# Division and output projection of a mixer taken into the last twenty tiles of an edge loop, and a softmax maximum found by halving

## The edit

Two edits in DVE's program, one changed wait in ACT's, and a new layout of four buffers. The instructions of PE, ACT, POOL and SP and their order stay.

First, `project()` becomes a list of 20 steps, and tile t of the second edge loop, for t from 64 to 83, does step t - 64 after its `weigh(t)`: steps 0 to 2 the reciprocal and the five divisions, 3 and 4 the low parts of the half weights, 5 to 9 the low parts of the five transposed tiles, 10 to 19 the ten bias additions.

Second, the maximum over a layer-1 chunk: four `tensor_tensor` maxima that halve 4992 of the 5000 numbers down to 312 (all eight heads at once, in the buffer `tree`), a copy of the last 8 numbers, one reduction over 320, and one negation. For chunk 0 it runs ahead of everything; ACT's exps of chunk 0 then wait for the whole chunk and not for pairs of heads. For the others its parts stand at h = 1 to 4. `tree` lies over `neg`, so DVE waits once for the DMA that reads `neg` (`filled[1]`).

```diff
+PROJ_STEPS = 5 + 3 * T
+PROJ_FROM = ET - PROJ_STEPS
+TREE = N // 2
...
                 def exps(u):
                     c, h = divmod(u, H)
-                    if l == 1:
+                    if h == 0:
                         act.wait_ge(max_ready[l], c + 1)
-                    elif c == 0:
-                        act.wait_ge(max_ready[l], h // 2 + 1)
-                    elif h == 0:
-                        act.wait_ge(max_ready[l], H // 2 + c)
...
                     weigh(t)
+                    if t >= PROJ_FROM:
+                        project(t - PROJ_FROM)
                 total(ET - 1)
...
+            def divide(t):
+
+                dve.tensor_tensor(b1[:, t, :].rearrange("p (h d) -> p h d", d=MD), mix_out[:, t, :, 0:MD],
+                                  mix_rden[:, t, :].unsqueeze(2).to_broadcast([P, MH, MD]), ALU.mult).then_inc(mixo_done, 1)
+
+            def project(i):
+
+                if i == 0:
                     dve.wait_ge(mix_used, len(MIX_STEPS))
                     dve.reciprocal(mix_rden[:, :, :], mix_out[:, :, :, MD]).then_inc(mixr_done, 1)
                     dve.wait_ge(mixr_done, 1)
...
+                if i < 3:
+                    for t in range(2 * i, min(2 * i + 2, T)):
+                        divide(t)
+                elif i < 5:
+                    weights_lo([i + 5])
+                elif i < 5 + T:
+                    transposed_lo(2, i - 5)
+                elif i < PROJ_STEPS:
+                    q, t = divmod(i - 5 - T, T)
+                    products_out(8 + q, x2, 3, "proj", tiles=(t,))
...
+                def halved(c, part):
+
+                    v = dl1[c % 3]
+                    if part == 0:
+                        dve.wait_ge(dl_loaded[l][c % 3], 16 * len(PARTS) * (c // 3 + 1))
+                        w = TREE * 8
+                        return dve.tensor_tensor(tree[:, 0:w], v[:, 0:w], v[:, w:2 * w], ALU.max)
+                    w = TREE * 8 // 2 ** part
+                    return dve.tensor_tensor(tree[:, 0:w], tree[:, 0:w], tree[:, w:2 * w], ALU.max)
+
+                def joined(c):
+
+                    w = TREE * 8 // 8
+                    after(dve.tensor_copy(tree[:, w:w + 8], dl1[c % 3][:, 2 * TREE * 8:N * 8]))
+                    after(dve.tensor_reduce(mxv[:, c, :], tree[:, 0:w + 8].rearrange("p (s h) -> p h s", h=H), AX.X, ALU.max))
+                    negate(c)
...
                 if l == 0:
-                    for h in range(0, H, 2):
-                        after(maxima(0, h, h + 2))
-                        negate(0, h, h + 2)
+                    dve.wait_ge(filled[1], 16)
+                    for part in range(4):
+                        after(halved(0, part))
+                    joined(0)
...
-                        if c + 1 < T and 1 <= h <= 4:
-                            last = maxima(c + 1, 2 * (h - 1), 2 * h)
-                            if h == 4:
-                                after(last)
-                                negate(c + 1)
+                        if c + 1 < T and 1 <= h <= 3:
+                            after(halved(c + 1, h - 1))
+                            if h == 3:
+                                after(halved(c + 1, 3))
+                        if c + 1 < T and h == 4:
+                            joined(c + 1)
```

## The computation

```python
def gatv2(x, src, dst, Ws, bs, Wd, bd, attn):      # layer 1: 8 heads of 96; layer 2: 1 head of 768
    fs = (x @ Ws + bs).reshape(-1, H, D)
    fd = (x @ Wd + bd).reshape(-1, H, D)
    e = jax.nn.leaky_relu(fs[src] + fd[dst], 0.2)
    logits = jnp.einsum('ehd,hd->eh', e, attn)
    m = jax.ops.segment_max(logits, dst, num_segments=N)
    ex = jnp.exp(logits - m[dst])
    denom = jax.ops.segment_sum(ex, dst, num_segments=N)
    alpha = ex / denom[dst]
    out = jax.ops.segment_sum(alpha[:, :, None] * fs[src], dst, num_segments=N)
    return jax.nn.elu(out)

# mixer, 12 heads of 64, 256 features
num = jnp.einsum('blhm,bhmd->blhd', q_p, kv)
den = jnp.einsum('blhm,bhm->blh', q_p, k_sum)
out = num / den[..., None]                          # the division
# ... then out @ proj_w.T + proj_b                  # the output projection

xn = _layernorm(x)
x = x + gnn(xn, src, dst) + mix(xn)
x = x + ffn(_layernorm(x))
```

## The kernel as it stood

| | |
|---|---|
| median of 3 runs | 1461.4 us (1452.87 to 1466.27) |
| the profiled execution: device time / span | 1459.95 us / 1458.2 us |
| busy share of the span: PE, DVE, ACT, POOL | 71%, 66%, 39%, 42% |
| chain that ended last, by engine | POOL 32%, PE 28%, DVE 14%, issue 12%, DMA 9%, ACT 3% |
| mean granted TensorE clock | 0.843 of full |

### Profiler output for the unedited kernel

How to read it: one execution, slowest core, us unless ns; L and a number is a source line. 1 busy time by engine, 2 the same in 40 slices (tenths; PEclk the granted TensorE clock), 3 DMA queues, 4 the chain that set the end, 5 groups by cost and what they waited for, 6 DMA issues and landing times.

```text
span 1458.2 us, 15833 instructions
## 1 busy us (share of the span) xinstructions
PE 1035.3 (71%) x5499; PEld 865.3 (59%) x5499; DVE 959.9 (66%) x1671; ACT 564.4 (39%) x735; POOL 609.0 (42%) x581
## 2 busy tenths in 40 slices
PE   6965554555551767798999999300885998999991
PEld 5953332333331767796777877300763998888871
DVE  6538777777774996644444444445368745999993
ACT  3304333333323768200444333200223413777770
POOL 0027777777770000005777777776000000233330
PEclk9978778767775888998999999755898699999995
DMA  9856666667668440237777767764411124999986
GB/s 338 322 185 176 198 197 197 198 198 199 194 178 199 111 121 1 76 111 256 223 222 215 223 194 210 239 196 134 96 65 59 60 87 162 392 406 400 406 351 180
DMA packets 85032, 290.84 MB, mean 199 GB/s; under 512 B 15970, under 2 KB 37768, under 8 KB 84341
## 3 DMA queue, kind: packets, MB, share of 16 engines
q0 software_dynamic: 34656, 145.11, 33.1%
q1 hardware_dynamic: 46822, 130.71, 26.6%
q10 hardware_dynamic: 3488, 14.16, 2.5%
HBM read 258.31 MB, written 31.62 MB: 199 GB/s over the span
## 4 chain that ended last, share of the span: by engine, by line
POOL 32%; PE 28%; DVE 14%; issue 12%; DMA 9%; ACT 3%; SPq 2%; DVEq 0%; POOLq 0%; ACTq 0%
POOL dense_logits L579 12%; POOL ring_s L568 11%; POOL ring_d L574 9%; PE ps L1413 9%; PE ps L1414 8%; PE ps L1415 8%; DMA ring_d<-table_dst,dst_i 4%; DVE mxv L1085 3%; DMA wraw<-in_W1d_dram 2%; ACT de L724 1%; DVE ring_s L998 1%; DVE de L1095 1%; DMA dl_b<-dense_logits 1%; DMA y_in<-y_rows 1%; DVE stats L888 1%
## 5 line engine op out<-in xcount | busy, mean ns | idle before, releaser
L998 DVE TENSOR_TENSOR ring_s<-ring_s,ring_d 128x776 f32<-128x776 f32 (+1 forms) x168 | 162.1, 965 | 270.7 <-DMA ring_d<-table_dst,dst_i 270.6
L568 POOL DMA_INDIRECT ring_s<-table_src,src_i x168 | 168.9, 1005 | 371.0 <-DVE fd_stage L927 309.8
L1469 PE MATMUL ps<-hot_s,hot_d 128*125 128x512 f16 (+1 forms) x840 | 180.2, 379 | 163.6 <-DVE hot_s L1005 163.5
L1469 PEld LDWEIGHTS ps<-hot_s,hot_d 128*125 128x125 f16 x840 | 113.5, 175 | 230.5 <-DVE hot_s L1005 174.0
L579 POOL DMA_INDIRECT dense_logits<-logits,cell_i x168 | 204.1, 1215 | 51.4 <-issue 50.9
L574 POOL DMA_INDIRECT ring_d<-table_dst,dst_i x168 | 165.5, 985 | 51.2 <-issue 51.2
L694 ACT ACTIVATE hot_d<-iota_h,dst_bias 128x626 f16<-128x626 f16 x84 | 68.6, 816 | 221.6 <-PE ps L1469 221.6
L606 POOL COPY gather_i<-lst 128x1 int32 (+1 forms) x16 | 7.4, 465 | 282.2 <-DVE lst L1333 187.1
L1413 PE MATMUL ps<-wp,at 128*125 128x384 f32 x300 | 104.6, 349 | 7.2 <-DVE at L911 4.1
L1414 PE MATMUL ps<-wp,at 128*125 128x384 f32 x300 | 103.4, 345 | 0.0
L1415 PE MATMUL ps<-wp,at 128*125 128x384 f32 x300 | 103.1, 344 | 0.0
(11 more groups left out here) (243 smaller groups left out, 2519.1 us busy)
## 6 DMA issues: line engine op xcount, KB each, us to landing
eraw<-in_moe_w_dram SPq DMA_DIRECT2D x50, 768.0 KB, 6.8
raw<-in_moe_w_dram SPq DMA_DIRECT2D x44, 768.0 KB, 7.3
dense_logits<-neg ACTq DMA_DIRECT2D x1, 12288.0 KB, 40.8
mix_w<-in_qkv_wT_dram SPq DMA_DIRECT2D x18, 384.0 KB, 6.8
dl_a<-dense_logits SPq DMA_DIRECT2D x2, 2187.5 KB
dl_b<-dense_logits SPq DMA_DIRECT2D x2, 2187.5 KB
y_in<-y_rows SPq DMA_DIRECT2D x5, 672.0 KB
ring_s<-table_src,src_i POOLq DMA_INDIRECT x168, 4.1
```

What stands on the lines that cost most here:

```text
L568: pool.indirect_dma_start(out=ring_s[:, j, 0:WL[l]], out_offset=None, in_=table_src[l], in_offset=bass.IndirectOffsetOnAxis(ap=src_i[:, t: ...
L998: dve.tensor_tensor(ring_s[:, j, 0:WL[l]], ring_s[:, j, 0:WL[l]], ring_d[:, j, 0:WL[l]], ALU.add).then_inc(z_ready[l], 1)
L1469: last = pe.matmul(ps[0:P, b, o:o + s1 - s0], hot_d[:, j, c * P:(c + 1) * P], hot_s[:, j, s0:s1], start=start and (n <= 5 or n == 9), stop ...
```

## Timing with the edit

The edit saved 2.7% of the run time.

The changed kernel takes **1419.8 us** (median of 4, 1419.09 to 1424.24) against 1459.3 for the kernel before (median of 4): a ratio of 0.9729, with an interval of 0.9697 to 0.9761. The profiled execution took 1419.24, its span is 1417.4. The forecast was 1413.5 with a range of 1400 to 1430: 40 us came where 46.5 were expected. The time alone lies nearer to the 1423.5 of the prediction's rival 2 than to the forecast; it is the stages that tell the two apart.

A forecast was written before the change was run, and what follows sets the result against it. POOL was taken to bound the second edge loop, and PE the second half of the projection behind it. Halving 10 us plus projection 36.5 (loop's 6 us included) off 1459.95 gave 1413.5 us, range 1400 to 1430.

The forecast's parts named there:

- rival 2: Layer-1 dense stage: the halving brings nothing, as ACT's chain bounds or dependent halvings cost more; 1423.5 us, chance 0.08.
- the loop: Second edge loop: divisions and splits with two SBUF inputs hold POOL's instructions, 6 us longer, bounds 0 and 14.
- rival 1: Second edge loop: POOL's starts fall between DVE's operations and the loop pays nothing; 1407.5 us, chance 0.10.
- the halving: Layer-1 dense stage: halving maxima replace strided reductions on DVE, 10 us off, bounds 6 and 13.
- rival 3: Second edge loop: all added operations hold POOL, with PSUM inputs too, 20.1 us in place of 6; 1427.5 us, chance 0.09.
- rival 4: Second edge loop: the mixer is not done at step 0, so DVE and then POOL stand; 1460 us and more, chance 0.05.
- cold products: Projection products on PE at the lower clock, 5.8 us each; the tenth would end at 1025, counted as 4 us.
- the last scatter's landing: After the second edge loop: the last scatter lands 2.09 us after its issue, a figure from layer 1.
- The loads: After the last scatter: five logits chunks, 1.56 MB, load in 8.9 us, bounds 7.9 and 10.2.
- random starts: Second edge loop: POOL starts taken as random, one per 1.38 us, giving 5.9 us of waiting.
- the cover of 11.2 us: Second edge loop: `edge_done` was raised 11.2 us before POOL's gather at 1005.80, so steps delay DVE, not POOL's waits.
- 8.7 us of slack: Second edge loop: step 0 comes 8.7 us after the mixer's end, so its wait is already met.

The follow-up runs named there:

- e2: The changed kernel with all 20 projection steps put back behind the second edge loop, so only the halving remains: 1450.2 us, ratio 0.9913.
- e4: The changed kernel with each half-weight split made in six operations of 384 columns and each division in three of 256: 1417.4 us, ratio 0.9699.
- e5: The changed kernel plus an unread maximum with two SBUF inputs (1.35 us) in each of the ten bias-addition tiles: 1426.1 us, ratio 0.978.
- e6: The changed kernel plus an unread reduction with one SBUF input (1.34 us) in each of the ten bias-addition tiles: 1424.5 us, ratio 0.975.
- e3: The changed kernel with the padding edges' sources spaced so that their layer-2 logits lie 16 bytes apart: 1415.6 us, ratio 0.9682.
- e1: The changed kernel with layer 1's strided reductions restored, so only the projection's move into the loop remains: 1428.2 us, ratio 0.9787.
- e8: The changed kernel with padding logits 16 bytes apart and splits and divisions in small pieces, together: 1409.3 us, ratio 0.9666.
- e9: The changed kernel with the padding edges' layer-2 logits 8 bytes apart, one execution: the last scatter landed in 3.77 us.

## Looking back

### Why the prediction was right, and where 6 us of it went

**The way is the forecast one.** The projection runs inside the loop, the logits load at once after the last scatter, POOL's instructions are stretched, and no other wait took over. None of the rivals came: the loop did not go free (rival 1), the halving gave most of its gain (rival 2), PSUM inputs did not hold POOL (rival 3; 0.98 us at 950.39), the mixer was in time (rival 4). The prediction's own range of 1403 to 1426 does not follow from its bounds at the top: 1413.5 with 8 for the loop, 4 for the halving, 1.3 for the loads and 4 for cold products is 1430.8.

**The mis-sized term: the last scatter's landing.** The forecast took 2.09 us from layer 1's last scatter; it was 7.40. That is 5.3 of the 5.4 us that the stage fell short. The row was for the same instruction, but for other cells: 32 bytes each, where layer 2 has 4 and the padding puts them side by side. The right row stood in the trace of before, among the DMA issues from 1015.2 to 1016.3 (output and input, queue, operation, count, median us from issue to landing):

```profile
dense_logits<-logits,cell_i POOLq DMA_INDIRECT x1, 8.2
```

It was hidden there behind the projection, and was not on any chain. The change takes away that cover, and so the length of the covered transfer itself should have been read at its own place.

**The rest of that stage.** SP's first load followed after 0.14 us (0.6 forecast). The loads took 8.5 us from the first issue (8.9): 1018.98 to 1027.45. Behind the last came 2.8 us and not 1.8, because two maxima stood behind it (at 1027.48 and the next), not one. These nearly cancel.

**The halving, 8.2 us for 10.** The operations cost the 6.6 us a chunk that were worked out; what gain was lost was lost where ACT does not wait for DVE. At chunk 1's start 0.7 of 2.3 us came, since ACT's copies waited for PE there. The whole shortfall is of the size by which two executions differ: counted from the landing of `dl_b`, after gained 8.4 us of the 10 and e2 9.5. Three chunks of 22.8 us, where before they took 25.2, give 2.35 each (2.7 forecast). ACT's wait for the ELU fell from at most 5.0 us to 3.6, as forecast (3.5):

```profile
ACT elu_m L745 <- DVE elu_m L1168: 11.3, 4, 3.6
```

That a two-input maximum and a reduction would cost the same per number, as the table in the Trainium skill's VectorE: DVE Perf Modes (section "The perf-mode tier table") has it, does not hold for a reduction over numbers eight apart: e2, which has the halving alone, is faster by 0.9% (0.6 to 1.2).

**The loop, +5.5 us for +6.** The mechanism is the one told: e4 and e5 move the excess both ways, and e6 shows that one input does not do it. Its size came from random starts, and that it met 6 so closely is partly luck: the same steps gave a loop of 86.4 us in e3 and 89.2 in e1, 4.6 and 7.4 over before's. In after nearly all of it lies in the tiles with divisions and splits: the excess over tiles 64 to 68 was 1.4 us before and is 6.8 now, which is 5.4 of the 5.5. The Trainium skill's inference in SBUF — State Buffer, section "Who interferes with whom", that a `tensor_tensor` leaves descriptor generation alone, is contradicted here by the 3.03 us at 940.11.

**What hid the steps.** The x reload went out at 962.17 in the loop. The gathers issued from 961 to 978 took 10.4 and 11.1 us to land, source and target rows in the median (4.1 and 4.5 before, from 961 to 975), and DVE waited up to 5.2 us for one. Its late tiles still stayed under the cover that was claimed: POOL has no wait on `edge_done` in after. But the cover of 11.2 us, read in a loop without the steps and the reload (where it was 8.9 at the least from tile 64 on), had shrunk to 1.1 (`edge_done` of tile 74, the gather that needs it, and the last tile's logits):

```profile
983.18 0.15 DVE L1043 TENSOR_TENSOR logits<-head_sum,ring_s 128x1 f32<-128x1 f32 x1
984.42 0.97 POOL L571 DMA_INDIRECT ring_s<-table_src,src_i  x1 [0.30 <-issue]
1010.43 0.15 DVE L1043 TENSOR_TENSOR logits<-head_sum,ring_s 128x1 f32<-128x1 f32 x1
```

At the last scatter it was 0.86, a place that the forecast did not look at; in e6 13.4 us more of DVE brought 3.4 us onto the path there. PE's products ran at the upper level after their start (from 966 to 975, the granted clock is 1.00), and no bias addition waited.

**The margin of rival 4 is smaller than it looked.** The end of the mixer moved between 910.9 and 932.2 us over the kernels of this study, none of which edits it; in the stretch from 650 to 700 us the granted clock was 0.97 in after, 0.83 in before and e3, 0.72 in e4, 0.70 in e8. A wait of 0.36 (e4) and 2.6 us (e5) at the reciprocal was the result, hidden under the same cover. The forecast's 8.7 us of slack was one execution's.

### What to carry to other kernels

When a change takes away what hid a transfer, read that transfer's own issue and landing in the profile, at its own place, cell size and neighbours; a row of the same instruction elsewhere is not its price. An operation put into the idle time of one engine can still be paid by another: long two-input VectorE operations in a loop of indirect DMAs are best cut into pieces. Slack under a loop covers a late engine only up to its size, and its smallest value counts: read it also at the loop's last tiles, where nothing is fetched ahead any more, and with the transfers that the change moves into the loop.

### What the hardware showed that was not expected

- A scatter of 4-byte cells, 127 of them side by side, lands 7.4 us after its issue, 3.8 us with the cells 8 bytes apart and 2.1 with 16 (after, e9, e3); in after the DMA engines are 0.01 busy meanwhile.
- A POOL instruction that is held by a run of short DVE operations gets in at the first boundary between two: 1.16 us in place of 3.03 (e4, after).
- The same mixer ended up to 21 us apart in the kernels of this study, with granted clocks of 0.70 (e8) to 0.97 (after) in one of its stretches; what decides this was not tried.
